# Opening of a two-layer expert kernel: silu of row 1 through tanh, the gelu table loaded earlier, transfers reordered, 11 warm-up matmuls for 14

## The chip, the cores and the metric

The kernel runs on one core of a Trainium2 chip. The metric is device time in microseconds (us) of one execution, lower is better. The engines are TensorE (PE, with its weight loads as PEld), VectorE (DVE), ScalarE (ACT), GpSimd (POOL) and SyncE (SP), which here only issues transfers.

## The reference

Eight rows (batch entries) of 256 positions x 128 features pass through two layers. `cond_8` (8 x 8) picks the experts of each row.

```
expert = argmax(cond_8, axis=-1)
up     = x @ W_up[expert].T + b_up ;  gate = x @ W_gate[expert].T + b_gate
x      = x + (silu(up) * gate) @ W_down[expert].T + b_down          # layer 0, hidden 256

mlp(x, g, u, d) = (gelu_tanh(x @ g) * (x @ u)) @ d                  # hidden 512
w, sel = top_2(softmax(cond_8)) , normalised
x      = x + sum_k w_k * mlp(x, skill[sel_k]) + mlp(x, shared)      # layer 1
```

All data are float32.

## The kernel before

**Tiling.** A row is one 128 x 256 tile (features on partitions). Layer 0 of a row is two chunks of 128 hidden units for up and two for gate, then two accumulated matmuls down. Layer 1 of a row is six steps: two for the shared MLP, two for the first expert, two for the second (`k` = 0, 1, 2). A step computes 256 hidden units: gate and up products into one PSUM bank each, gelu on ScalarE, the product on VectorE, and the product down into `out1_ps`. Steps are numbered through the kernel, n = 6 b + s.

**Split products.** Except for rows 0 and 1 in layer 0, each float32 product is made of three matmuls on values split in two parts, a rounded one (`_hi`) and its rest (`_lo`): `product3` (L723 to L729) does w_hi x m_hi, w_lo x m_hi, w_hi x m_lo. So each weight piece has to be rounded (a CAST, here on ScalarE, in one case on VectorE) and subtracted (`rest_...`, mostly on GpSimd) before TensorE can use it. Rows 0 and 1 of layer 0 use plain float32 matmuls (`up0_first`, `gate0_first_rows`, `down0_first`, L743 to L766), each of which shows as two matmuls in the trace.

**Order.** The order on each engine is written out by hand, one program for each engine; semaphores tie them. There is no scheduler. The opening of each engine, ahead of the regular loop `layer1`, is:

- SP (L291 to L302): layer-0 weights of rows 0 and 1, the shared MLP in two loads (`SHARED_LOADS`, 512 and 1024 columns), first expert of row 0 (1536 columns in one load), x of rows 2 and 3, layer-0 weights of row 2, second expert of row 0, and so on. ScalarE issues the load of x of rows 0 and 1.
- TensorE (L860 to L880): 14 matmuls on zeros (`keep_warm`), row 0 of layer 0, up and gate of row 1 of layer 0, step 0, step 1, `down0_first(1)`, then `layer1`, whose step s issues up and gate of step s + 2, then down of step s; after step 1 it has `up0(2)` (layer 0 of row 2).
- ScalarE (L521 to L533): Exp with its table load; a dummy Silu that loads silu's table (L524); silu of row 0; rounding of shared piece 0; silu of row 1; a dummy gelu that loads gelu's table (L528); rounding of the first expert's piece 0 (L513), of shared piece 2 (L518); gelu of step 0; the first expert's piece 1; then `layer1`. From row 2 on, the silu of layer 0 is made as tanh on ScalarE (L450, bias halved by `halve_bias` on GpSimd), sigmoid = 0.5 tanh + 0.5 (L362 on GpSimd, L596 on VectorE for row 2) and (up + bias) x sigmoid on VectorE (L604); tanh needs no table other than gelu's in this program.
- VectorE (L704 to L716): softmax, `product0(0)`, `residual0(0)`, rounding and rest of x1 of row 0, rounding and rest of shared piece 1 (L566, L571), `product0(1)` (L617), the product of step 0 (L653), then `layer1`.
- GpSimd (L391 to L400): rest of shared piece 0 (L330), of the first expert's piece 0 (L342), of shared piece 2, of the first expert's piece 1, bias and weights of row 2 (L355, L324), second expert (L336).

**A tile that sits apart.** The split hidden values of a step go to a ring of three tiles, except in the steps named in `APART` = (1, 5, 11, 23), which use one tile pair `h1_hi_apart`, `h1_lo_apart` in another region of SBUF (`slot`, L171).

Of the kernel before, what the change touches and what calls it, by code (L numbers as in the profile page):

```python
# [42 lines left out]
SHARED_LOADS = ((0, DOWN1 // 2), (DOWN1 // 2, W1))  # L43
# [6 lines left out]
UP_RING = 3  # L50
LAG = 2
APART = (1, 5, 11, 23)
# [13 lines left out]
WARM = 14  # L66
# [3 lines left out]
def program(nc, x_t, cond, w0_packed, w1_packed, shared_packed, out_t):  # L70
    ctx = ExitStack()
    with ctx:
# [82 lines left out]
        def up0_at(b, c):  # L155

            if b == 0:
                return chunk((up0_ps, gate1_ps[0])[c], c)
            return chunk(gate1_ps[1] if b == 1 else up0_ps, c)

        def gate0_at(b, c):

            if b < AHEAD:
                return chunk(up1_ps[2] if b else (gate0_ps, up1_ps[1])[c], c)
            return chunk(gate0_ps, c)
# [25 lines left out]
        shared_loaded = [sem(f"shared_loaded{n}") for n in range(len(SHARED_LOADS))]  # L191
        w1_loaded = [[sem(f"w1_loaded{k}_{j}") for j in range(2)] if k else None for k in range(MLPS)]
        routed = sem("routed")
# [60 lines left out]
        @block.sync  # L254
        def _(sp):
            sp.dma_start(route_sb[:, :], cond.rearrange("(b e) -> b e", e=E)).then_inc(route_loaded, 16)
            sp.dma_start(cond_sb[:, :, :].rearrange("p b e -> p (b e)"),
                         cond.partition_broadcast(P)).then_inc(cond_loaded, 16)

            def load_shared(n):  # L260
                lo, hi = SHARED_LOADS[n]
# [36 lines left out]
            load1(0, 2)  # L298
            load_x(2)
            load1(1, 1)  # L300
            load0(AHEAD + 1)
            load1(1, 2)  # L302
            for b in range(B):
                if b + 2 < B:
                    load1(b + 2, 1)
                if b:
                    store(b - 1)
                if b + 2 < B:
                    load1(b + 2, 2)
                if b + 2 + AHEAD < B:  # L310
                    load0(b + 2 + AHEAD)
            store(B - 1)
            sp.wait_ge(stored, 16 * B)


        @block.gpsimd
        def _(pool):
# [40 lines left out]
            def sigmoid(b):  # L358

                pool.wait_ge(tanh0_done, b - AHEAD + 1)  # L360
                pool.wait_ge(silu0_done, b - AHEAD)
                nc.gpsimd.tensor_scalar(sigmoid0[:, :], tanh0[:, :], 0.5, 0.5, ALU.mult, ALU.add  # L362
                                        ).then_inc(sigmoid0_done, 1)
# [42 lines left out]
        def _(act):  # L406
# [29 lines left out]
            def silu(b):  # L436


                act.wait_ge(w0_loaded[b], 16)
                for c in range(C0):  # L440
                    act.wait_ge(up0_first_ready, C0 * b + (C0 if b else c + 1))
                    nc.scalar.activation(chunk(silu0[b], c), up0_at(b, c), ACT.Silu,  # L442
                                         bias=bias0(b, c)).then_inc(silu0_first, 1)

            def half_tanh(b):

                act.wait_ge(bias0_ready, b - AHEAD + 1)
                act.wait_ge(up0_ready, b - AHEAD + 1)
# [61 lines left out]
            def round_w1_first(n):  # L510
                lo, hi = W1_FIRST[n]
                act.wait_ge(w1_loaded[1][0], 16)
                nc.scalar.copy(w1_hi[1][:, lo:hi], w1_raw[1][0][:, lo:hi]).then_inc(w1_hi_first[n], 1)  # L513

            def round_shared(n):
                lo, hi = SHARED_PIECES[n]
                act.wait_ge(shared_loaded[1 if n else 0], 16)
# [21 lines left out]
        def _(dve):  # L539
# [54 lines left out]
            def sigmoid(b):  # L594
                dve.wait_ge(tanh0_done, b - AHEAD + 1)
# [4 lines left out]
            def silu(b):  # L600
                if b > AHEAD:
                    dve.wait_ge(sigmoid0_done, b - AHEAD)
                for c in range(C0):
                    ins = nc.vector.scalar_tensor_tensor(chunk(silu0[0], c), up0_at(b, c), bias0(b, c),  # L604
# [3 lines left out]
            def product0(b):  # L608

                if b >= AHEAD:  # L610
                    dve.wait_ge(gate0_ready, b - AHEAD + 1)
                    dve.wait_ge(silu0_done, b - AHEAD + 1)
                for c in range(C0):
                    if b < AHEAD:
                        dve.wait_ge(gate0_first, b * C0 + c + 1)
                        dve.wait_ge(silu0_first, b * C0 + c + 1)
                    nc.vector.scalar_tensor_tensor(chunk(h0_at(b), c), gate0_at(b, c), bias0(b, C0 + c),  # L617
                                                   chunk(silu0[b if b < AHEAD else 0], c),
# [92 lines left out]
            round_shared(1)  # L711
            rest_shared(1)
            product0(1)
# [8 lines left out]
        def _(pe):  # L722
# [20 lines left out]
            def up0_first(b):  # L743

                pe.wait_ge(w0_loaded[b], 16)
                for c in range(C0):
                    cols = slice(UP0 + c * P, UP0 + (c + 1) * P)
                    nc.tensor.matmul(up0_at(b, c), raw0(b)[:, cols], row(x, b), start=True, stop=True  # L748
                                     ).then_inc(up0_first_ready, 1)
# [43 lines left out]
            def up1(n, b, s, first=False):  # L793
# [52 lines left out]
            def layer1(b, first=False, with0=True, last=False):  # L846

                for s in range(STEPS):
# [26 lines left out]
            pe.wait_ge(silu0_first, AHEAD * C0)  # L875
            up1(1, 0, 1)
            down0_first(1)
# [48 lines left out]
```

## Time and profile before

| | |
|---|---|
| median of 3 runs | 130.03 us (129.86 to 130.57) |
| the profiled execution's own time | 129.63 us |
| its span on the core | 127.7 us |
| TensorE busy | 122.8 us, 96% of the span |
| ScalarE busy | 99.9 us, 78% |
| VectorE / GpSimd busy | 90.7 us, 71% / 86.3 us, 68% |
| chain that ended last | PE 90%, ACT 5%, DVE 2%, issue 1% |
| DMA | 18.85 MB, mean 148 GB/s |

The profile is one execution. Shares are of the span. The chain that ended last is followed back from the last instruction to what released it each time; busy time of an engine off that chain costs nothing by itself. The difference between own time and span, 1.9 us, lies around the span.

### The profile page before, as it was taken

Reading aid. Unit: us, or ns where it says so; the run is one execution under the profiler, and the core shown is the slowest. Engines: PE = TensorE matmul, PEld = TensorE weight load, DVE = VectorE, ACT = ScalarE, POOL = GpSimd, SP = SyncE. Lnnn points to the kernel's source line nnn. Section 1 sums busy time; section 2 is a strip of 40 time slices with the busy share of each in tenths; the row PEclk is TensorE's granted clock in tenths of the full one; section 3 lists DMA queues with packets and bytes.
Section 4 is the critical chain, followed back from the end, with each engine's and each line's share of the span. In section 5 each row is a group of like instructions: output and inputs, shape, how many; then the busy total and the mean of one; then the engine's idle time right before and its main releaser. Section 6 shows DMA issues by size and latency. Waiting matters only on the chain.

```text
span 127.7 us, 2832 instructions
## 1 busy us (share of the span) xinstructions
PE 122.8 (96%) x1010; PEld 119.6 (94%) x1010; DVE 90.7 (71%) x177; ACT 99.9 (78%) x186; POOL 86.3 (68%) x74
## 2 busy tenths in 40 slices
PE   4999989999999999999999999999999999999991
PEld 4769889999999999999999999999999999999991
DVE  3547596799549976499539976499539975758591
ACT  4445999999779985999779985998769965985660
POOL 0003499999986995599776995599665972597000
PEclk9999999999999999999999999999999999999999
DMA  2599997197287017910595018500590010001001
GB/s 89 146 347 349 416 419 305 33 271 300 57 291 303 33 21 283 286 73 0 173 299 190 1 22 291 228 0 0 142 382 15 5 44 3 0 0 41 5 0 41
DMA packets 5502, 18.85 MB, mean 148 GB/s; under 512 B 752, under 2 KB 1776, under 8 KB 5488
## 3 DMA queue, kind: packets, MB, share of 16 engines
q1 hardware_dynamic: 5344, 18.41, 41.6%
q10 hardware_dynamic: 144, 0.26, 0.6%
q8 instruction: 8, 0.13, 0.5%
q14 instruction: 6, 0.05, 0.1%
HBM read 17.62 MB, written 1.05 MB: 146 GB/s over the span
## 4 chain that ended last, share of the span: by engine, by line
PE 90%; ACT 5%; DVE 2%; issue 1%; ACTq 0%; DVEq 0%
PE up_ps L725 10%; PE up_ps L726 10%; PE up_ps L729 10%; PE gate_ps L725 9%; PE gate_ps L726 9%; PE gate_ps L729 9%; PE out_ps L725 9%; PE out_ps L729 9%; PE out_ps L726 9%; PE out_ps L865 4%; ACT silu L442 1%; ACT L528 1%; PE out_ps L764 1%; ACT w_hi L513 1%; ACT gelu_h L463 1%; PE gate_ps L748 1%
## 5 line engine op out<-in xcount | busy, mean ns | idle before, releaser
L336 POOL TENSOR_TENSOR w_lo<-w_raw,w_hi 128x512 fp32r<-128x512 f32 (+1 forms) x31 | 56.4, 1844 | 10.7 <-ACT w_hi L434 10.4
L649 DVE SCALAR_TENSOR_TENSOR up_ps<-gelu_h,mix,up_ps 128x512 f32<-128x512 f32 x31 | 23.3, 753 | 23.2 <-PE up_ps L729 22.2
L463 ACT ACTIVATE gelu_h<-gate_ps 128x512 f32<-128x512 f32 (+1 forms) x49 | 28.8, 590 | 10.8 <-PE gate_ps L729 10.5
L725 PE MATMUL gate_ps<-x_hi,w_hi 128*128 128x256 f32 x107 | 29.8, 278 | 0.0
L726 PE MATMUL up_ps<-x_hi,w_lo 128*128 128x256 f32 x107 | 29.6, 276 | 0.0
L726 PE MATMUL gate_ps<-x_hi,w_lo 128*128 128x256 f32 x107 | 29.6, 276 | 0.0
L725 PE MATMUL up_ps<-x_hi,w_hi 128*128 128x256 f32 x107 | 29.6, 276 | 0.0
L729 PE MATMUL gate_ps<-x_lo,w_hi 128*128 128x256 f32 x107 | 29.6, 276 | 0.0
L729 PE MATMUL up_ps<-x_lo,w_hi 128*128 128x256 f32 x107 | 29.6, 276 | 0.0
L665 DVE TENSOR_TENSOR h_lo<-up_ps,h_hi 128x512 fp32r<-128x512 f32 x43 | 29.4, 684 | 0.1
L434 ACT CAST w_hi<-w_raw 128x512 fp32r<-128x512 f32 (+1 forms) x31 | 26.0, 844 | 2.1 <-PE out_ps L729 2.1
L470 ACT CAST h_hi<-up_ps 128x512 fp32r<-128x512 f32 x43 | 25.1, 583 | 0.4 <-DVE up_ps L649 0.4
L725 PE MATMUL out_ps<-h_hi,w_hi 128*128 128x256 f32 x88 | 24.5, 278 | 0.4 <-DVE h_lo L665 0.4
L729 PE MATMUL out_ps<-h_lo,w_hi 128*128 128x256 f32 x88 | 24.5, 278 | 0.0
L726 PE MATMUL out_ps<-h_hi,w_lo 128*128 128x256 f32 x88 | 24.3, 276 | 0.0
L725 PEld LDWEIGHTS gate_ps<-x_hi,w_hi 128*128 128x128 f32 x107 | 20.1, 188 | 0.6 <-POOL w_lo L342 0.4
L725 PEld LDWEIGHTS up_ps<-x_hi,w_hi 128*128 128x128 f32 x107 | 20.1, 188 | 0.0
L729 PEld LDWEIGHTS up_ps<-x_lo,w_hi 128*128 128x128 f32 x107 | 20.1, 188 | 0.0
L729 PEld LDWEIGHTS gate_ps<-x_lo,w_hi 128*128 128x128 f32 x107 | 20.1, 188 | 0.0
L726 PEld LDWEIGHTS up_ps<-x_hi,w_lo 128*128 128x128 f32 x107 | 20.1, 188 | 0.0
L726 PEld LDWEIGHTS gate_ps<-x_hi,w_lo 128*128 128x128 f32 x107 | 20.1, 188 | 0.0
L725 PEld LDWEIGHTS out_ps<-h_hi,w_hi 128*128 128x128 f32 x88 | 16.5, 188 | 0.7 <-issue 0.6
(103 smaller groups left out, 194.2 us busy)
## 6 DMA issues: line engine op xcount, KB each, us to landing
w_raw<-w SPq DMA_DIRECT2D x16, 768.0 KB, 5.7
w_raw<-w SPq DMA_DIRECT2D x8, 386.5 KB, 6.0
out_t<-x SPq DMA_DIRECT2D x8, 128.0 KB, 4.4
w_raw<-shared SPq DMA_DIRECT2D x1, 512.0 KB, 5.7
x<-x_t SPq DMA_DIRECT2D x1, 512.0 KB, 8.5
x<-x_t ACTq DMA_DIRECT2D x1, 256.0 KB, 2.5
w_raw<-shared SPq DMA_DIRECT2D x1, 256.0 KB, 4.3
x<-x_t SPq DMA_DIRECT2D x1, 256.0 KB, 7.1
```

The source lines that it names most:

```text
L336: nc.gpsimd.tensor_tensor(w1_lo[k][:, lo:hi], w1_raw[k][odd][:, lo:hi], w1_hi[k][:, lo:hi].bitcast(F32), ALU.subtract).then_inc(w1_split[k ...
L434: nc.scalar.copy(w1_hi[k][:, lo:hi], w1_raw[k][odd][:, lo:hi]).then_inc(w1_hi_done, 1)
L442: nc.scalar.activation(chunk(silu0[b], c), up0_at(b, c), ACT.Silu, bias=bias0(b, c)).then_inc(silu0_first, 1)
L463: nc.scalar.activation(gelu_h[s % H_RING][:, cols], gate1_ps[s % GATE_RING][:, cols], ACT.Gelu_apprx_tanh).then_inc(gelu_done, 1)
L470: nc.scalar.copy(h_hi[slot(n)][:, cols], h_at(s, parts)[:, cols]).then_inc(h_hi_done, 1)
L513: nc.scalar.copy(w1_hi[1][:, lo:hi], w1_raw[1][0][:, lo:hi]).then_inc(w1_hi_first[n], 1)
L649: ins = nc.vector.scalar_tensor_tensor(h_at(s, parts)[:, cols], gelu_h[r][:, cols], mix[:, bass.ds(b * TOP_K + k - 1, 1)], up, ALU.mult, A ...
L665: nc.vector.tensor_tensor(h_lo[r][:, cols], h_at(s, parts)[:, cols], h_hi[r][:, cols].bitcast(F32), ALU.subtract).then_inc(h_lo_done, 1)
L725: nc.tensor.matmul(out, w_hi, m_hi, start=start, stop=False)
L726: nc.tensor.matmul(out, w_lo, m_hi, start=False, stop=False)
L729: return nc.tensor.matmul(out, w_hi, m_lo, start=False, stop=stop)
L865: nc.tensor.matmul(out1_ps[:, :], zeros_w[:, :], zeros_m[:, :], start=True, stop=True)
```

## The change

Seven edits, all in the opening:

1. `WARM` 14 -> 11: three matmuls on zeros fewer.
2. SP issues layer-0 weights of row 0, shared piece 0, layer-0 weights of row 1, shared piece 1, the first expert's columns 0 to 512, shared piece 2, the first expert's remaining columns, and then as before. So shared comes in three loads for two and the first expert in two for one.
3. ScalarE loads gelu's table right behind the rounding of shared piece 0, rounds shared piece 1 (VectorE did), and computes tanh for row 1 where it computed silu.
4. GpSimd gets `halve_bias(1)` and `sigmoid(1)` ahead of the first expert's rest; VectorE gets `silu(1)` ahead of `product0(1)` and loses the rounding of shared piece 1.
5. `down0_first(1)` on TensorE moves from ahead of step 2's up and gate to behind them.
6. Up and gate of row 1 go to PSUM banks `up0_ps` and `gate0_ps`, so that the waits of step 1 for silu and of step 2 for `h0_done` go.
7. `APART` (1, 5, 11, 23) -> (5, 11, 23, 35).

```diff
-SHARED_LOADS = ((0, DOWN1 // 2), (DOWN1 // 2, W1))
-APART = (1, 5, 11, 23)
+APART = (5, 11, 23, 35)
-WARM = 14
+WARM = 11
...
+            def load1_first():
+                sp.wait_ge(routed, 1)
+                expert = sp.value_load(top_i[0:1, 0:1], min_val=0, max_val=E - 1)
+                w, cut = w1_packed[bass.ds(expert, 1), :, :].rearrange("e p n -> (e p) n"), DOWN1 // 2
+                sp.dma_start(w1_raw[1][0][:, 0:cut], w[:, 0:cut]).then_inc(w1_first_loaded, 16)
+                load_shared(2)
+                sp.dma_start(w1_raw[1][0][:, cut:W1], w[:, cut:W1]).then_inc(w1_loaded[1][0], 16)
...
             load0(0)
+            load_shared(0)
             load0(1)
-            load_shared(0)
             load_shared(1)
-            load1(0, 1)
+            load1_first()
             load_x(1)
...
             rest_shared(0)
+            halve_bias(1)
             pool.wait_ge(shared_split[1], 1)
+            sigmoid(1)
             rest_w1_first(0)
...
             silu(0)
             round_shared(0)
-            silu(1)
             nc.scalar.activation(table_out[:, 1:2], table_in[:, :], ACT.Gelu_apprx_tanh)
+            round_shared(1)
+            half_tanh(1)
             round_w1_first(0)
...
             rest_x1(0)
-            round_shared(1)
             rest_shared(1)
+            silu(1)
             product0(1)
...
-                    if ready is up1_ready and n == UP_RING - 1:
-                        pe.wait_ge(h0_done, AHEAD * C0)
...
                         up1((b + 1) * STEPS + ahead - STEPS, b + 1, ahead - STEPS)
+                    if first and s == 0:
+                        down0_first(1)
                     down1(b * STEPS + s, b, s, first, HALF if last and s == STEPS - 1 else 1)
...
             up1(0, 0, 0, first=True)
-            pe.wait_ge(silu0_first, AHEAD * C0)
             up1(1, 0, 1)
-            down0_first(1)
             layer1(0, first=True)
```

ScalarE, from the silu of row 0 to gelu of step 0, before (a row names line, operation, output<-input, size and the semaphores it waits for):

```order
L442 ACTIVATE silu_0<-gate_ps,w_raw 128x256 [waits up0_first_ready]
L518 CAST w_hi<-w_raw_0 128x512 [waits shared_loaded0]
L442 ACTIVATE silu_1<-gate_ps,w_raw 128x256 [waits up0_first_ready,w0_loaded1]
L442 ACTIVATE silu_1<-gate_ps,w_raw 128x256 [waits up0_first_ready]
L528 ACT_TABLE_LOAD
L528 ACTIVATE table_out<-table_in 128x1
L513 CAST w_hi<-w_raw_0 128x512 [waits w1_loaded1_0]
L518 CAST w_hi<-w_raw_0 128x512 [waits shared_loaded1]
L463 ACTIVATE gelu_h_0<-gate_ps 128x512 [waits gate1_ready]
```

The same stretch now:

```order
L450 ACTIVATE silu_0<-gate_ps,w_raw 128x256 [waits up0_first_ready]
L526 CAST w_hi<-w_raw_0 128x512 [waits shared_loaded0]
L535 ACT_TABLE_LOAD
L535 ACTIVATE table_out<-table_in 128x1
L526 CAST w_hi<-w_raw_0 128x512 [waits shared_loaded1]
L458 ACTIVATE tanh<-up_ps,half_bup 128x256 [waits up0_ready,bias0_ready]
L458 ACTIVATE tanh<-up_ps,half_bup 128x256
L521 CAST w_hi<-w_raw_0 128x512 [waits w1_first_loaded]
L526 CAST w_hi<-w_raw_0 128x512 [waits shared_loaded2]
L471 ACTIVATE gelu_h_0<-gate_ps 128x512 [waits gate1_ready]
```

The table load stands ahead of everything that belongs to row 1, and tanh has taken silu's place behind it.

GpSimd, from its first subtraction on, before:

```order
L330 TENSOR_TENSOR w_lo<-w_raw_0,w_hi 128x512 [waits shared_hi_done0]
L342 TENSOR_TENSOR w_lo<-w_raw_0,w_hi 128x512 [waits w1_hi_first0,shared_split1]
L330 TENSOR_TENSOR w_lo<-w_raw_0,w_hi 128x512 [waits shared_hi_done2]
L342 TENSOR_TENSOR w_lo<-w_raw_0,w_hi 128x512 [waits w1_hi_first1]
L355 TENSOR_SCALAR half_bup<-w_raw 128x2 [waits w0_loaded2]
```

and now:

```order
L335 TENSOR_TENSOR w_lo<-w_raw_0,w_hi 128x512 [waits shared_hi_done0]
L360 TENSOR_SCALAR half_bup<-w_raw 128x2 [waits w0_loaded1]
L368 TENSOR_SCALAR sigmoid<-tanh 128x512 [waits tanh0_done,shared_split1]
L347 TENSOR_TENSOR w_lo<-w_raw_0,w_hi 128x512 [waits w1_hi_first0]
L335 TENSOR_TENSOR w_lo<-w_raw_0,w_hi 128x512 [waits shared_hi_done2]
L347 TENSOR_TENSOR w_lo<-w_raw_0,w_hi 128x512 [waits w1_hi_first1]
L360 TENSOR_SCALAR half_bup<-w_raw 128x2 [waits w0_loaded2]
```

The sigmoid of row 1 now stands ahead of the first expert's rest, and waits for VectorE's `shared_split1` and ScalarE's tanh.

## Rows read from the trace of the kernel before

**Rows 1.** Chain of waits, 11 to 14 us: start us, us, engine and what.
```profile
12.11 1.28 ACT L528
...
13.41 0.20 ACT table_out L528
...
13.62 0.62 ACT w_hi L513
```
**Rows 2.** Timeline of PE and PEld: start us, us, engine, line, operation, [idle before, releaser].
```profile
2.21 2.34 PE L865 MATMUL out_ps<-zeros_m,zeros_w 128*128 128x512 f32 x5
...
6.35 0.87 PE L865 MATMUL out_ps<-zeros_m,zeros_w 128*128 128x512 f32 x3
...
7.05 0.59 PE L748 MATMUL up_ps<-x,w_raw 128*128 128x256 f32 x2
...
15.72 0.19 PEld L725 LDWEIGHTS gate_ps<-x_hi,w_hi 128*128 128x128 f32 x1 [0.41 <-POOL w_lo L342]
...
17.80 0.36 PE L725 MATMUL out_ps<-h_hi,w_hi 128*128 128x256 f32 x1 [0.44 <-DVE h_lo L665]
...
22.19 0.19 PEld L725 LDWEIGHTS gate_ps<-x_hi,w_hi 128*128 128x128 f32 x1 [0.20 <-POOL w_lo L336]
```
**Rows 3.** Timeline of ACT, 8 to 23 us.
```profile
8.12 0.47 ACT L442 ACTIVATE silu<-gate_ps,w_raw 128x256 f32<-128x256 f32 x1
...
11.25 0.84 ACT L442 ACTIVATE silu<-gate_ps,w_raw 128x256 f32<-128x256 f32 x2 [1.27 <-PE gate_ps L748]
...
16.15 0.58 ACT L470 CAST h_hi<-up_ps 128x512 fp32r<-128x512 f32 x1
...
18.40 1.60 ACT L434 CAST w_hi<-w_raw 128x1024 fp32r<-128x1024 f32 x2
...
22.22 0.85 ACT L450 ACTIVATE tanh<-up_ps,half_bup 128x256 f32<-128x256 f32 x2
```
**Rows 4.** Timeline of DVE, 11 to 16 us.
```profile
11.51 0.42 DVE L638 TENSOR_TENSOR x_lo<-x,x_hi 128x256 fp32r<-128x256 f32 x1
...
12.31 0.69 DVE L571 TENSOR_TENSOR w_lo<-w_raw,w_hi 128x512 fp32r<-128x512 f32 x1
12.92 0.87 DVE L617 SCALAR_TENSOR_TENSOR h_first<-up_ps,w_raw,silu 128x256 f32<-128x256 f32 x2
15.36 0.70 DVE L653 TENSOR_TENSOR up_ps<-gelu_h,up_ps 128x512 f32<-128x512 f32 x1 [1.57 <-ACT gelu_h L463]
```
**Rows 5.** POOL: line L362 (ns min/median/max), and its timeline from 19.7 us.
```profile
L362 POOL TENSOR_SCALAR sigmoid<-tanh x5: 623/623/625, 37.4 to 94.6; 128x512 f32<-128x512 f32 x5
...
19.73 5.09 POOL L336 TENSOR_TENSOR w_lo<-w_raw,w_hi 128x1024 fp32r<-128x1024 f32 x3
```
**Rows 6.** SP's issues, then DMA view of single issues: KB, us from issue to landing.
```profile
3.50 1.49 SPq L275 DMA_DIRECT2D w_raw<-w  x2
...
9.50 0.35 SPq L283 DMA_DIRECT2D w_raw<-w  x1
...
w_raw<-w SPq DMA_DIRECT2D x1, 386.5 KB, 2.9
...
w_raw<-w SPq DMA_DIRECT2D x1, 386.5 KB, 4.1
...
w_raw<-w SPq DMA_DIRECT2D x1, 768.0 KB, 7.6
```
**Rows 7.** Stretch: us, busy (count) of PE, PEld, DVE, ACT, POOL, clock, DMA share, GB/s.
```profile
11.70:15.70 4.00, 4.00 (x30) 3.52 (x28) 2.40 (x6) 3.96 (x9) 1.31 (x2) 1.00 1.01 406
```
**Rows 8.** Timeline of PE, first and last row of two unbroken stretches.
```profile
22.41 0.28 PE L726 MATMUL gate_ps<-x_hi,w_lo 128*128 128x256 f32 x1
...
25.71 0.28 PE L729 MATMUL up_ps<-x_lo,w_hi 128*128 128x256 f32 x1
...
26.69 0.28 PE L725 MATMUL gate_ps<-x_hi,w_hi 128*128 128x256 f32 x1
...
30.09 0.28 PE L725 MATMUL out_ps<-h_hi_apart,w_hi 128*128 128x256 f32 x1
```

More of the change, by code:

```diff
@@ L155, in up0_at @@
         def up0_at(b, c):
[L157 to L159 removed]
+            return chunk((up0_ps, gate1_ps[0])[c] if b == 0 else up0_ps, c)
         def gate0_at(b, c):
[L163 to L165 removed]
+            return chunk((gate0_ps, up1_ps[1])[c] if b == 0 else gate0_ps, c)
         def out0_at(b):
@@ L190, in program @@
         w0_loaded = [sem(f"w0_loaded{j}") for j in range(W0_RING)]
-        shared_loaded = [sem(f"shared_loaded{n}") for n in range(len(SHARED_LOADS))]
+        shared_loaded = [sem(f"shared_loaded{n}") for n in range(len(SHARED_PIECES))]
         w1_loaded = [[sem(f"w1_loaded{k}_{j}") for j in range(2)] if k else None for k in range(MLPS)]
+        w1_first_loaded = sem("w1_first_loaded")
         routed = sem("routed")
@@ L260, in load_shared @@
             def load_shared(n):
-                lo, hi = SHARED_LOADS[n]
+                lo, hi = SHARED_PIECES[n]
                 sp.dma_start(w1_raw[0][0][:, lo:hi], shared_packed[:, lo:hi]).then_inc(shared_loaded[n], 16)
@@ L358, in sigmoid @@
             def sigmoid(b):
-                pool.wait_ge(tanh0_done, b - AHEAD + 1)
-                pool.wait_ge(silu0_done, b - AHEAD)
+                pool.wait_ge(tanh0_done, b)
+                if b > AHEAD:
+                    pool.wait_ge(silu0_done, b - 1)
                 nc.gpsimd.tensor_scalar(sigmoid0[:, :], tanh0[:, :], 0.5, 0.5, ALU.mult, ALU.add
@@ L440, in silu @@
                 for c in range(C0):
-                    act.wait_ge(up0_first_ready, C0 * b + (C0 if b else c + 1))
+                    act.wait_ge(up0_first_ready, c + 1)
                     nc.scalar.activation(chunk(silu0[b], c), up0_at(b, c), ACT.Silu,
@@ L445, in half_tanh @@
             def half_tanh(b):
-                act.wait_ge(bias0_ready, b - AHEAD + 1)
-                act.wait_ge(up0_ready, b - AHEAD + 1)
+                act.wait_ge(bias0_ready, b)
+                act.wait_ge(up0_ready, b)
                 for c in range(C0):
@@ L594, in sigmoid @@
             def sigmoid(b):
-                dve.wait_ge(tanh0_done, b - AHEAD + 1)
+                dve.wait_ge(tanh0_done, b)
                 nc.vector.tensor_scalar(sigmoid0[:, :], tanh0[:, :], 0.5, 0.5, ALU.mult, ALU.add
@@ L600, in silu @@
             def silu(b):
-                if b > AHEAD:
-                    dve.wait_ge(sigmoid0_done, b - AHEAD)
+                if b != AHEAD:
+                    dve.wait_ge(sigmoid0_done, b - (b > AHEAD))
                 for c in range(C0):
-                    ins = nc.vector.scalar_tensor_tensor(chunk(silu0[0], c), up0_at(b, c), bias0(b, c),
+                    ins = nc.vector.scalar_tensor_tensor(chunk(silu0[b == 1], c), up0_at(b, c), bias0(b, c),
                                                          chunk(sigmoid0, c), ALU.add, ALU.mult)
@@ L608, in product0 @@
             def product0(b):
+                if b:
+                    dve.wait_ge(silu0_done, b)
                 if b >= AHEAD:
                     dve.wait_ge(gate0_ready, b - AHEAD + 1)
-                    dve.wait_ge(silu0_done, b - AHEAD + 1)
                 for c in range(C0):
@@ L615, in product0 @@
                         dve.wait_ge(gate0_first, b * C0 + c + 1)
-                        dve.wait_ge(silu0_first, b * C0 + c + 1)
+                    if b == 0:
+                        dve.wait_ge(silu0_first, c + 1)
                     nc.vector.scalar_tensor_tensor(chunk(h0_at(b), c), gate0_at(b, c), bias0(b, C0 + c),
-                                                   chunk(silu0[b if b < AHEAD else 0], c),
+                                                   chunk(silu0[b == 1], c),
                                                    ALU.add, ALU.mult).then_inc(h0_done, 1)
@@ L747, in up0_first @@
                     cols = slice(UP0 + c * P, UP0 + (c + 1) * P)
-                    nc.tensor.matmul(up0_at(b, c), raw0(b)[:, cols], row(x, b), start=True, stop=True
-                                     ).then_inc(up0_first_ready, 1)
+                    last = nc.tensor.matmul(up0_at(b, c), raw0(b)[:, cols], row(x, b), start=True, stop=True)
+                    if b == 0:
+                        last.then_inc(up0_first_ready, 1)
+                if b:
+                    last.then_inc(up0_ready, 1)
             def gate0_first_rows(b):
```

8 lines of the change are left out of this document (2 added, 6 removed).

## The prediction

> **What bounds the kernel now.** I read the page first: TensorE is busy 96% of the span and makes up 90% of the chain that ended last, while ScalarE, VectorE and GpSimd stand at 78%, 71% and 68%. After some 26 us TensorE runs without a gap, so the end moves only if TensorE starts earlier or loses fewer gaps in the opening. The timeline of TensorE shows where these are [rows 2]: the reader is to see row 0's first matmul at 7.05 us, right behind the warm-ups, and then three waits, 0.41 us at 15.72 for GpSimd, 0.44 at 17.80 for VectorE, 0.20 at 22.19 for GpSimd. There is a fourth hesitation between 25.71 and the next stretch [rows 8]. The chain of waits then tells what stood behind them: between 12.11 and 13.62 us it lies on ScalarE, in the load of gelu's table and its dummy activation [rows 1], with silu of row 1 ahead of it, which had made ScalarE idle 1.27 us [rows 3]. The three waits are echoes of that: everything on ScalarE from 12.11 to about 23 is back to back, and GpSimd and VectorE take their work from it.
>
> **Row 0 starts earlier.** Three warm-ups less: the last ones start 0.23 us apart (6.35, 6.58, 6.82, then 7.05) [rows 2], so the eleventh would hand over at 6.35, 0.70 us earlier. But row 0's weights, issued at 3.50, land 2.9 us later, at 6.40 [rows 6], and a weight load comes first, one more 0.23: 6.63, and I take 6.70 for the hop of the semaphore. Gain 0.35 us. The best case is 0.42. The worst: shared piece 0 (256 KB) now is issued right behind these weights, and nothing was for 1.14 us (1.49 less 0.35 [rows 6]). If it held them up by its full bytes at 406 GB/s [rows 7], that is 0.63 us, and row 0 would start 0.28 us later than before. I take a value near the good end, since the piece stands behind them in the same queue. The clock: five warm-ups from 2.21 on take 2.34 us, the three from 6.35 on 0.87 [rows 2], the first at the 1.2 GHz level and the others at 2.4, while the granted clock reads 1.00 [rows 7]. The rise lies before the twelfth, so the eleven reach it; I book nothing.
>
> **ScalarE.** Silu of row 0 ends at 8.59 [rows 3], now 8.24. The rounding of shared piece 0 takes 0.62 (as in [rows 1]) and can start when the piece is there: 6.40 + 0.63 = 7.0 at best, and 8.74 at worst, when the second transfer of before landed (4.64 + 4.1 [rows 6]). So it ends between 8.9 and 9.4. Load and dummy take 1.51 (12.11 to 13.62 [rows 1]): done by 10.4 to 10.9, in time in which ScalarE had stood idle. Rounding shared piece 1 adds 0.62 here, and then tanh waits for row 1's up products: 11.25 - 0.35 = 10.90 [rows 3]. Tanh is priced as the two of row 2, 0.85 against silu's 0.84 [rows 3]: equal. It ends at 11.8, or at 12.4 at worst.
>
> **VectorE and GpSimd, the new chain.** The rest of x1 starts at 11.51 - 0.35 = 11.16 and takes 0.42, then the rest of shared piece 1 0.69 [rows 4]: 12.2 to 12.3. GpSimd's sigmoid waits for both this and tanh; five rows give it 0.62 [rows 5]: done at 12.9. What is queued behind that wait on GpSimd is the first expert's piece 0. It takes 1.27 (a quarter of the 5.09 us for 2048 columns [rows 5]), so is done at 14.2, where TensorE, 0.35 earlier throughout, is through with step 1 at 14.33: the wait at 15.72 is gone. VectorE then has silu of row 1, two operations priced as product0's two, 0.87, product0 itself 0.87, and the product of step 0, 0.70 [rows 4]: 12.9 + 0.05 + 0.87 + 0.87 + 0.70 = 15.4. ScalarE's rounding of that product began at 16.15 [rows 3] and now can at 15.4: 0.75 to 0.8 us earlier. VectorE's rounding of shared piece 1, which ScalarE took over, leaves the chain; that is already in the 12.2.
>
> **TensorE behind it.** Step 2's twelve matmuls from 14.33 at 0.118 (3.30 us for 28 intervals, [rows 8]) end at 15.75. The moved `down0_first(1)` has its input at 14.7 and takes four matmuls of some 0.22 (two in 0.43 counts from start to start at 7.05 [rows 2]): 16.7. Down of step 0 needs rounding and rest of step 0's product: 15.4 + 0.58 [rows 3] + 0.68 = 16.7 (a rest of 512 columns as in [rows 4]). So the wait at 17.80 goes as well, and this down starts 1.1 us earlier.
>
> **What is late next.** ScalarE ran unbroken from 16.15 to the second expert's rounding at 18.40 [rows 3]; that now starts at 17.6. Its data landed at 9.50 + 7.6 = 17.1 [rows 6], half a microsecond before. GpSimd's subtraction, which stood behind its own queue until 19.73 [rows 5], starts when the 1024 columns are rounded, 17.6 + 1.1 = 18.7. So step 4's products on TensorE move from 22.19 to 21.2, 1.0 us earlier, still behind a wait of 0.2 to 0.3. Tanh of row 2 at 22.22 [rows 3] and what VectorE makes of it move by 0.8 to 1.0, and set the last hesitation at 25.8. Between the two I take 0.9. SP issues two transfers more ahead of the second expert (some 0.4 us each, and the queue is several us ahead of the data): nothing. The tile set apart leaves step 1 and comes to step 35: six matmuls at 0.118 for 0.113 each way [rows 8], 0.03 against 0.03, nothing.
>
> **The sum.** 129.63 - 0.9 = 128.7 us for the profiled execution; that one lies 0.4 below the median of the runs, and against 130.03 it is **129.1 us**. A difference of 0.5%, 0.65 us, is about what a measurement of this kernel can tell from no change.
>
> **Rivals.**
>
> *Row 0's weights come late.* Shared piece 0 delays them by up to 0.63 us. For it: the second transfer of before, with two close behind it, took 4.1 us to land where the first took 2.9 [rows 6]. Against: it also had the first ahead of it. The gain shrinks from 0.9 to 0.27: 129.8, within 0.5%.
>
> *Transfers in more pieces cost.* A load of 386.5 KB alone takes 2.9 us [rows 6], its bytes at 406 GB/s 0.95: 1.95 us do not scale with size. If the two additional transfers each put this into the queue, the second expert would land at 21.0 where 17.6 is wanted, 3.4 us late: 130.03 - 0.9 + 3.4 = 132.5. It decides from 0.5 us of delay on. Against: in 11.70 to 15.70 the engines were at a share of 1.01 and moved 406 GB/s [rows 7], with several transfers ending in it, so the fixed part is hidden behind the next one's bytes. The Trainium skill, SBUF — State Buffer, section "The DMA setup-cost knee", says that every transfer pays some 2 us whatever its size, and that one should join transfers into the largest one; that speaks against this change, and by it alone the number would be this rival's.
>
> *TensorE falls into its slower pitch and stays there.* The same kind of matmul came every 0.118 us from 22.41 to 25.71 and every 0.113 from 26.69 to 30.09 (30 intervals) [rows 8]. The first began behind a wait, the second some matmuls behind another, so a wait seems to draw which one holds. The new waits fall elsewhere. If the slower one holds behind the last hesitation (now at 24.9), it costs 4.1% of the time it lasts: 0.2 us until the set-apart tile of step 5 at about 29, and, if such a tile doesn't end it, 0.8 until step 11 (about 44), 1.9 until step 23 (about 72), 4.2 to the end. The result is 129.3, 129.9, 131.0 or 133. It is slower than before by over 0.65 us from 38 us of it on. Against: the four executions of before (129.63 to 130.57) lie within 0.94 us, so none can hold a slow stretch of over 23 us that another lacks.
>
> **How the numbers follow.** Forecast 0.60; weights late 0.20; pieces 0.05; slower pitch 0.12, half of it beyond step 11; that the switch or the new chain through GpSimd holds things up by some 0.5 us elsewhere 0.03. Faster by over 0.5%: 0.60. Within: 0.20 + 0.06 + 0.03 = 0.29. Slower: 0.05 + 0.06 = 0.11. The range: at best all the waits named go (1.05 us) and row 0 gains 0.42, 1.5 in all, against 129.63 128.2; upward I go to 130.4, which holds weights late and the shorter of the slow stretches.
>
> **What would show it.** The profile of the changed kernel is to have: row 0's first matmul at 6.7; gelu's table loaded between about 9 and 10.3; tanh of row 1 near 10.9; GpSimd's sigmoid near 12.3; step 2's matmuls right behind step 1's, near 14.3; first down near 16.7; the second expert's first matmul near 21.2; and from 26 us on a pitch of 0.113. It would be wrong if row 0 starts at 7.0 or later, if shared piece 1 or the weights of row 1 land after 11, if ScalarE waits for the second expert, or if six matmuls take 0.71 us where before they took 0.68.

## The result, and the profile after

| | before | changed |
|---|---|---|
| median (range) of 4 runs each | 130.0 us (129.86 to 130.57) | 128.63 us (128.43 to 128.74) |
| ratio, 95% interval | | 0.9899 [0.9875, 0.9923] |
| the profiled execution / its span | 129.63 / 127.7 us | 128.72 / 126.8 us |
| chain that ended last | in the table of before | PE 91%, DMA 4%, DVE 1%, ACT 1% |

Faster by 1.0%, by more than the 0.5% that a measurement can tell from no change. The two profiled executions lie 0.91 us apart, the medians 1.37; both differences are taken up below. The ratios, here and in the experiments, leave out executions more than 1.5% above the fastest of the same kernel: three of e12 and three of e7, so that e7 has no ratio.

The timeline of TensorE after the change (start us, us, engine, line, operation, idle time before and its releaser) stands against [rows 2] and [rows 8]:

```profile
1.62 4.96 PE L874 MATMUL out_ps<-zeros_m,zeros_w 128*128 128x512 f32 x11 [1.62 <-DVE zeros_m L551]
6.85 0.67 PE L754 MATMUL up_ps<-x,w_raw 128*128 128x256 f32 x2 [0.28 <-DMA w_raw<-w]
7.36 0.59 PE L754 MATMUL gate_ps<-x,w_raw 128*128 128x256 f32 x2
...
14.59 0.28 PE L731 MATMUL gate_ps<-x_hi,w_hi 128*128 128x256 f32 x1
...
16.71 0.44 PE L731 MATMUL out_ps<-h_hi,w_hi 128*128 128x256 f32 x1
...
24.81 0.39 PE L731 MATMUL out_ps<-h_hi,w_hi 128*128 128x256 f32 x1
...
25.62 0.28 PE L731 MATMUL gate_ps<-x_hi,w_hi 128*128 128x256 f32 x1
...
29.16 0.28 PE L731 MATMUL out_ps<-h_hi_apart,w_hi 128*128 128x256 f32 x1
...
30.57 0.28 PE L731 MATMUL gate_ps<-x_hi,w_hi 128*128 128x256 f32 x1
```

The waits of 0.41, 0.44 and 0.20 us in [rows 2] have no row here any more: between 9.04 and 24.81 us no matmul waits for another engine by over 0.2 us. Step 2 (14.59) follows right behind step 1, the first product down (16.71) is 1.09 us earlier than its 17.80 before. From 25.62 to 30.57 there are 42 matmuls, 0.118 us apart; only behind the tile set apart (29.16) do they come 0.113 apart. The hesitation ahead of 24.81 is the last one of the opening; in the kernel before it stood 1.08 us later:

```profile
25.89 0.39 PE L725 MATMUL out_ps<-h_hi,w_hi 128*128 128x256 f32 x1
```

ScalarE's timeline against [rows 1] and [rows 3], with the table load now between silu of row 0 and tanh of row 1:

```profile
8.36 0.61 ACT L526 CAST w_hi<-w_raw 128x512 fp32r<-128x512 f32 x1
8.99 1.28 ACT L535 ACT_TABLE_LOAD   x1
10.28 0.20 ACT L535 ACTIVATE table_out<-table_in 128x1 f32<-128x1 f32 x1
...
11.16 0.84 ACT L458 ACTIVATE tanh<-up_ps,half_bup 128x256 f32<-128x256 f32 x2
11.89 0.62 ACT L521 CAST w_hi<-w_raw 128x512 fp32r<-128x512 f32 x1
...
15.25 0.59 ACT L478 CAST h_hi<-up_ps 128x512 fp32r<-128x512 f32 x1 [0.56 <-DVE up_ps L659]
...
17.51 1.59 ACT L442 CAST w_hi<-w_raw 128x1024 fp32r<-128x1024 f32 x2
```

The first expert's piece 0 is rounded at 11.89 where it was at 13.62 [rows 1], 1.73 us earlier. Only half of that arrives at the rounding of step 0's product (15.25 for 16.15), since that now waits for VectorE, which works through the new chain. The same timeline of VectorE and of GpSimd, against [rows 4] and [rows 5]:

```profile
10.73 0.29 DVE L640 CAST x_hi<-x 128x256 fp32r<-128x256 f32 x1
...
11.39 0.68 DVE L575 TENSOR_TENSOR w_lo<-w_raw,w_hi 128x512 fp32r<-128x512 f32 x1
12.82 0.88 DVE L608 SCALAR_TENSOR_TENSOR silu<-up_ps,w_raw,sigmoid 128x256 f32<-128x256 f32 x2 [0.74 <-POOL sigmoid L368]
```
```profile
12.16 0.62 POOL L368 TENSOR_SCALAR sigmoid<-tanh 128x512 f32<-128x512 f32 x1 [1.67 <-DVE w_lo L575]
12.75 1.29 POOL L347 TENSOR_TENSOR w_lo<-w_raw,w_hi 128x512 fp32r<-128x512 f32 x1
...
18.65 5.10 POOL L341 TENSOR_TENSOR w_lo<-w_raw,w_hi 128x1024 fp32r<-128x1024 f32 x3 [0.43 <-ACT w_hi L442]
```

GpSimd's sigmoid is put down to VectorE's rest of shared piece 1, which ended at 12.07; tanh ended at 12.00, so the two came nearly together. The first expert's rest follows at once, and the second expert's starts at 18.65 instead of 19.73 [rows 5].

### The profile page after: what moved, and what is told of

It reads as the page before. It is cut to its first block, busy times and chain, and to the rows that moved or that the text cites. A ratio compares the mean times of both kernels' runs of the same rounds, so it can differ in the third digit from the quotient of the medians.

```text
span 126.8 us, 2832 instructions
## 1 busy us (share of the span) xinstructions
PE 122.1 (96%) x1007; PEld 119.0 (94%) x1007; DVE 90.4 (71%) x178; ACT 100.3 (79%) x187; POOL 87.2 (69%) x76
## 4 chain that ended last, share of the span: by engine, by line
PE 91%; DMA 4%; DVE 1%; ACT 1%; SPq 1%; issue 1%; ACTq 0%
PE up_ps L732 11%; PE up_ps L735 11%; PE up_ps L731 11%; PE gate_ps L731 10%; PE gate_ps L732 10%; PE gate_ps L735 10%; PE out_ps L731 9%; PE out_ps L735 9%; PE out_ps L732 9%; DMA w_raw<-w 3%; PE up_ps L754 1%; DMA route_sb<-cond 1%; PE out_ps L773 1%; PE up_ps L773 1%; PE gate_ps L763 1%; ACT silu L450 1%
```

## The experiments

Twelve kernels in three groups, each group with runs of the kernel before on the same chip (medians 129.76, 129.9, 129.93 us). Ratios are to those.

| kernel | median us (runs) | ratio, 95% | profiled execution, us |
|---|---|---|---|
| e1 changed kernel again | 129.0 (8) | 0.9929 [0.9903, 0.9954] | 129.03 |
| e2 14 warm-ups | 129.03 (7) | 0.9933 [0.9906, 0.996] | 129.36 |
| e3 shared piece 0 issued later | 128.66 (6) | 0.9911 [0.9882, 0.9941] | 128.67 |
| e4 first tile at step 3 | 128.8 (9) | 0.9927 [0.99, 0.9954] | 128.81 |
| e5 changed, no tile apart | 132.13 (4) | 1.0177 [1.0134, 1.0221] | 131.79 |
| e7 before, no tile apart | 133.38 (4) | none | 133.41 |
| e8 only the transfers | 129.95 (12) | 0.9996 [0.9973, 1.0018] | 130.21 |
| e9 only tanh and the table | 130.1 (12) | 1.0017 [0.9993, 1.0041] | 130.47 |
| e6 before, 11 warm-ups | 129.78 (12) | 0.9993 [0.997, 1.0016] | 129.81 |
| e10 first expert in one piece | 129.63 (12) | 0.9981 [0.9962, 1.0] | 129.51 |
| e11 e3 with earlier tiles | 128.71 (6) | 0.9912 [0.9884, 0.994] | 128.73 |
| e12 8 warm-ups | 130.36 (12) | 1.0003 [0.996, 1.0045] | 130.44 |

### The change taken apart

**Only the transfers (e8).** The kernel before, with the new order and cut of the loads:

```
-            load0(1)
             load_shared(0)
+            load0(1)
             load_shared(1)
-            load1(0, 1)
+            load1_first()
...
```

`load1_first` issues half of the first expert, shared piece 2, and the other half; the lines left out are `load1_first` itself and the semaphores that ScalarE's roundings wait for.

> The kernel before with the new order and cut of the transfers alone (14 warm-ups, silu of row 1 on ScalarE, gelu's table behind it). Theory (ScalarE's order with the table behind silu of row 1 holds the opening): gelu's table still loads from 12.1 us, first rounding of the expert at 13.6, the waits at 15.7 and 17.8 stay, 0.0 to 0.2 us faster than before. Rival (the late landing of the first expert at 13.6 held it): 0.5 us or more faster.

Measured: 0.9996, no change. ScalarE's timeline in it:

```profile
11.60 0.84 ACT L451 ACTIVATE silu<-gate_ps,w_raw 128x256 f32<-128x256 f32 x2 [2.17 <-PE gate_ps L757]
12.46 1.28 ACT L537 ACT_TABLE_LOAD   x1
```

The data are there early, and ScalarE idles 2.17 us in one piece with nothing that it may do. Before it idled nearly as long, but in two pieces, 0.78 us for shared piece 0 (row under e6) and 1.27 for row 1's products [rows 3]. The load of the table still stands behind silu of row 1, and TensorE's wait for VectorE (0.42 at 18.02) with it. Its first transfer was issued at 4.08 instead of 3.50, because the routing data landed later in that execution, so its own early times are 0.3 to 0.6 late; the median over twelve runs doesn't hang on that.

**Only tanh and the table (e9).** The changed kernel with the loads, the warm-ups and the tiles of before:

```
-WARM = 11
+WARM = 14
-APART = (5, 11, 23, 35)
+APART = (1, 5, 11, 23)
...
             load0(0)
-            load_shared(0)
             load0(1)
+            load_shared(0)
             load_shared(1)
-            load1_first()
+            load1(0, 1)
...
```

> The kernel before with tanh for row 1, the earlier table load and the moved work on GpSimd, VectorE and TensorE, but with the transfers as before (shared piece 0 behind row 1's weights, landing at 9.3; the first expert whole, landing at 13.6), 14 warm-ups and the old places of the set-apart tile. Theory (both parts are needed): the table load starts at 10.0 instead of 9.0, the first expert's rounding waits until 13.6, GpSimd's rest of it ends near 15.0 to 15.5, and the wait of TensorE at 15.7 stays in part: 0.2 to 0.6 us faster than before. Rival (the tanh part alone carries the gain): 0.8 us or more faster.

Measured: 1.0017, no change either, where 0.2 to 0.6 us of gain were expected. Its ScalarE:

```profile
10.30 0.62 ACT L527 CAST w_hi<-w_raw 128x512 fp32r<-128x512 f32 x1 [1.24 <-DMA w_raw<-shared]
10.93 1.28 ACT L536 ACT_TABLE_LOAD   x1
...
12.85 0.84 ACT L459 ACTIVATE tanh<-up_ps,half_bup 128x256 f32<-128x256 f32 x2
```

With the old order of loads shared piece 0 is late, the table behind it comes at 10.93 instead of 8.99, tanh at 12.85 instead of 11.16, and step 0's product is rounded at 16.92: later than in the kernel before (16.15 [rows 3]). Neither part brings a gain that these intervals show, and with both and 14 warm-ups (e2, further down) the ratio is 0.9933 [0.9906, 0.996]: the gain needs the two together.

Two things bear on that. Both profiles, e8's and e9's, also fell into the slower pitch of TensorE at row 3's first matmuls (35.8 and 36.1 us) and left it at the set-apart tile of step 11 (44.99 and 45.38), some 10 us or 0.4 us of time, which the profiles of before and of the changed kernel don't have. How many of the twelve executions had it isn't known, so a part could be worth a few tenths more than its ratio says. The opening alone is free of this: the last hesitation, at 25.89 before and 24.81 in the changed kernel, stands at 26.12 in e8 (whose routing data were 0.58 late) and at 26.50 in e9. And e2 differs from e8 and e9 together in the places of the tiles too, which no run changed alone in the kernel before; but before, e8 and e9 all run in the faster pitch from 47 us on, but for a tile's own matmuls, so a tile at step 35 had no slow stretch to end there.

**The first expert in one transfer (e10).**

```
-                sp.dma_start(w1_raw[1][0][:, 0:cut], w[:, 0:cut]).then_inc(w1_first_loaded, 16)
                 load_shared(2)
-                sp.dma_start(w1_raw[1][0][:, cut:W1], w[:, cut:W1]).then_inc(w1_loaded[1][0], 16)
+                sp.dma_start(w1_raw[1][0][:, :], w).then_inc(w1_loaded[1][0], 16)
...
```

> The changed kernel with the first expert in one transfer (1536 columns) behind shared piece 2; the order of the others stays. Theory (the half piece is wanted at 11.9 us and would now land with the whole at 13.6): ScalarE waits from 12 to 13.6 us ahead of the expert's first rounding, GpSimd ends its rest at 15.5 instead of 14.0, TensorE waits 0.9 us at 14.6, and the kernel is 0.6 to 1.0 us slower than the changed one. Rival (slack behind it takes this up, or the cut costs as much as it gives): within 0.2 us of the changed kernel.

Measured: 129.63 us, where the changed kernel and its near relatives gave 128.6 to 129.0: 0.6 to 1.0 us given back. Rows of its ScalarE and of its TensorE:

```profile
11.05 0.84 ACT L457 ACTIVATE tanh<-up_ps,half_bup 128x256 f32<-128x256 f32 x2
13.51 0.62 ACT L520 CAST w_hi<-w_raw 128x512 fp32r<-128x512 f32 x1 [1.62 <-DMA w_raw<-w]
```
```profile
15.54 0.39 PE L730 MATMUL gate_ps<-x_hi,w_hi 128*128 128x256 f32 x1 [0.90 <-POOL w_lo L346]
```

ScalarE has the time (tanh at 11.05) but waits 1.62 us for the data, and TensorE pays 0.90 of it at step 2. Most of the gain hangs on the cut: without it 0.9981 [0.9962, 1.0] is left.

**The kernel before with 11 warm-ups (e6).** `WARM = 14` became `WARM = 11`, nothing else.

> The kernel before with 11 warm-ups and nothing else changed. Theory (TensorE's clock rises and row 0's weights land at their own times, so the three warm-ups delay row 0 by some 0.4 us, but what waits at 15.7 to 22.2 us hangs on gelu's table and the first expert's landing at 13.6): row 0 starts near 6.8, the wait at 15.7 grows, and the end comes 0.0 to 0.3 us earlier than before. Rival (all of the earlier start reaches the end): 0.35 us or more.

Measured: 0.9993, no change, though row 0's first matmul stood at 6.79 (7.05 before). Again two rows, of its ScalarE and its TensorE:

```profile
10.42 0.62 ACT L518 CAST w_hi<-w_raw 128x512 fp32r<-128x512 f32 x1 [2.02 <-DMA w_raw<-shared]
```
```profile
12.69 0.36 PE L735 MATMUL gate_ps<-x_hi,w_hi 128*128 128x256 f32 x1 [0.85 <-POOL w_lo L330]
```

The earlier start runs into a wait for shared piece 0, so this profile doesn't say what 11 warm-ups would give without it. This shows something that the one profile of before could not: there that piece was rounded at 9.36 (the row is below), here at 10.42, in e9 at 10.30, in e7 at 10.91, all with the old order of loads. The profiled execution of before had drawn an early landing. In the nine profiles with the new order and 11 or 14 warm-ups ScalarE takes it up at 8.28 to 9.12, behind its own silu, never behind the transfer (shared piece 1 was waited for by 0.39 us in e4 and 0.22 in e11). That is a second thing that the new order buys, and it fits the larger gain in the medians (1.37 us) than between the two profiles (0.91); that it is the whole difference wasn't shown. The slow stretch of e8 and e9, if executions of before have it too, would serve as well.

Kernel before, ScalarE:

```profile
9.36 0.62 ACT L518 CAST w_hi<-w_raw 128x512 fp32r<-128x512 f32 x1 [0.78 <-DMA w_raw<-shared]
```

### Row 0's start

**The changed kernel again (e1),** no edit, for the spread.

> The changed kernel again, as the yardstick of this call. All theories: ratio to before 0.988 to 0.992 (128.4 to 128.8 us), row 0's first matmul near 6.85 us, six matmuls in 0.71 us from 25 to 29 us and in 0.68 behind the set-apart tile of step 5.

Measured: 129.0 us, ratio 0.9929, just outside the 0.988 to 0.992 expected, for the first comparison's 0.9899; the intervals overlap.

**14 warm-ups in the changed kernel (e2).** `WARM = 11` became `WARM = 14`.

> The changed kernel with 14 warm-ups again. Theory (the weights of row 0, landing at 6.71 us in the changed kernel, set its start, so the three warm-ups only gave back what the weights took): row 0's first matmul at 7.05, 0.1 us later at row 0's end, and the end of the kernel 0.1 us later, no more. Rival (the warm-ups are worth the 0.35 us of the forecast): 0.3 us or more slower than the changed kernel.

**8 warm-ups (e12).** `WARM = 11` became `WARM = 8`.

> The changed kernel with 8 warm-ups. Theory (from 11 on the weights, not the warm-ups, set row 0's start, so fewer give nothing, and TensorE stands idle for 1.6 us before row 0): row 0 starts at 6.8 as with 11; if the clock has not risen by then its matmuls run at the 1.2 GHz level, row 0 ends up to 0.9 us later and the time is 0.2 to 1.0 us more than the changed kernel's. Rival (the clock rises all the same): the same time as with 11.

TensorE's first rows of e1, e2 and e12:

```profile
1.62 5.06 PE L874 MATMUL out_ps<-zeros_m,zeros_w 128*128 128x512 f32 x11 [1.62 <-DVE zeros_m L551]
6.76 1.05 PE L754 MATMUL up_ps<-x,w_raw 128*128 128x256 f32 x2
7.65 0.59 PE L754 MATMUL gate_ps<-x,w_raw 128*128 128x256 f32 x2
```
```profile
1.62 6.23 PE L874 MATMUL out_ps<-zeros_m,zeros_w 128*128 128x512 f32 x14 [1.62 <-DVE zeros_m L551]
7.68 0.59 PE L754 MATMUL up_ps<-x,w_raw 128*128 128x256 f32 x2
```
```profile
1.62 3.78 PE L874 MATMUL out_ps<-zeros_m,zeros_w 128*128 128x512 f32 x8 [1.62 <-DVE zeros_m L551]
6.88 1.19 PE L754 MATMUL up_ps<-x,w_raw 128*128 128x256 f32 x2 [1.49 <-DMA w_raw<-w]
7.87 1.06 PE L754 MATMUL gate_ps<-x,w_raw 128*128 128x256 f32 x2
8.72 1.06 PE L763 MATMUL gate_ps<-x,w_raw 128*128 128x256 f32 x2
```

In e1 row 0's first pair takes 0.89 us to the next (7.65 less 6.76), in the changed kernel's profile 0.51. The clock still stood at the 1.2 GHz level when it began. In e12 row 0's pairs come 0.85 us apart from the second on, twice the 0.43 of the kernel before (7.05 [rows 2] to the row below): the whole row at 1.2 GHz. Its warm-ups, 0.47 us each, never left that level, and 1.49 us of idleness followed. The windows view of e12 (columns as in [rows 7]) reads a granted clock of 1.00 all the while:

```profile
6.90:10.40 3.50, 3.50 (x8) 2.48 (x8) 0.70 (x3) 1.89 (x4) 0.38 (x1) 1.00 0.91 234
```

Kernel before, TensorE:

```profile
7.48 0.59 PE L748 MATMUL gate_ps<-x,w_raw 128*128 128x256 f32 x2
```

The moment of the rise differs from execution to execution. With 14 warm-ups the second pair stood at 7.48 (before), 8.12 (e2), 7.38 (e7) and 7.95 (e9), mean 7.73; with 11 at 7.36 (the changed kernel's first profile), 7.65 (e1), and 7.27 to 7.35 in six others (e3, e4, e5, e6, e10, e11), mean 7.35; e8, whose weights were issued 0.58 late, is left out. So three warm-ups less give 0.38 us on average (four profiles that spread over 0.74 us against eight), and only 0.12 in the pair of profiles compared. At the end of the kernel it doesn't show: e1 and e2 have medians of 129.0 and 129.03, with intervals about 0.5% wide, so a gain of 0.4 us there is neither shown nor excluded. Eight are too few: 130.36 against e11's 128.71 in the same group, 1.65 us more, where 0.2 to 1.0 was expected. TensorE begins row 0's down products at 10.44 us in e12 and at 9.04 in the changed kernel, which is 1.4 us of it. Two of e12's twelve executions took 128.59 and 128.63, the others 130.19 to 131.0; what those two had otherwise wasn't recorded.

**Shared piece 0 issued later (e3).** It is put behind the reading of the expert's number for row 1, 0.6 us later (4.48 for 3.88):

```
-            load_shared(0)
-            load0(1)
+            load0(1, lambda: load_shared(0))
```

`load0` calls it between its `value_load` and its `dma_start`.

> The changed kernel, but SP issues shared piece 0 behind the read of row 1's expert number, some 0.75 us later, and right ahead of row 1's weights, whose issue stays where it is. Theory (the piece right behind row 0's weights held them up by 0.3 us): the weights land 2.9 us after issue again, at 6.4, row 0 starts at 6.6 to 6.7, and the end comes 0.1 to 0.2 us earlier than in the changed kernel. Rival (the landing at 3.2 is scatter between executions): the landing stays at 3.2 and nothing moves. Danger: shared piece 0 lands after 8.4 and ScalarE waits for it.

Row 0's weights landed 3.16 us after their issue, against 3.21 in the changed kernel, whose chain of waits has the row

```profile
3.50 3.21 DMA w_raw<-w
```

With the piece 0.98 us behind it instead of 0.38 it is no faster: the 2.9 us of [rows 6] was an early one, and the other profiles show 3.1 to 3.3 whatever follows, e6, e7 and e9 with the old order among them (3.2 each). The piece behind delays nothing that can be seen. The median, 128.66, can't be told from e4's 128.8 or e1's 129.0.

### The pitch and the tile set apart

**The first tile at step 3 (e4).** `APART = (5, 11, 23, 35)` became `(3, 11, 23, 35)`.

> The changed kernel with the set-apart tile in step 3 where it was in step 5. Theory (a wait can leave TensorE in the slower pitch of 0.118 us, and the matmuls that read the set-apart tile bring it back): six matmuls take 0.71 us only until down of step 3 at 24.8, and 0.68 from 25.5 on, 0.15 us faster than the changed kernel. Rival (the end of the slower pitch at 29 us had nothing to do with the tile): slower pitch from 24.8 to 29 as before, or until the tile of step 11, up to 0.6 us slower.

TensorE in e4:

```profile
25.02 0.39 PE L731 MATMUL out_ps<-h_hi_apart,w_hi 128*128 128x256 f32 x1
...
26.20 0.28 PE L731 MATMUL gate_ps<-x_hi,w_hi 128*128 128x256 f32 x1
```

The faster pitch (0.113) begins some 1.1 us behind the tile here, as it does behind the tile at 29.16 in the changed kernel. That the tile did it isn't shown by this run, though: it stands right behind a wait, and in the kernel before, e5, e8, e9 and e10 the same wait was followed by the faster pitch with no tile near. A tile in the midst of the faster pitch gives the same picture, eight steps of some 0.118 us from matmul to matmul and then 0.113 again, as e10 has it:

```profile
29.91 0.28 PE L730 MATMUL out_ps<-h_hi_apart,w_hi 128*128 128x256 f32 x1
...
30.86 0.28 PE L734 MATMUL up_ps<-h_lo,w_hi 128*128 128x256 f32 x1
```

What speaks for the tile are the slow stretches that ran up to one: behind 25 us there are eight such in the fourteen profiles, in the changed kernel, e1, e2, e3, e6 and e12 up to the tile of step 5, in e8 and e9 up to that of step 11. Each ended there, and none ended anywhere else. In the median e4 is not to be told from the others of its group.

**No tile at all (e5, e7).** `APART = ()`, in the changed kernel and in the kernel before.

> The changed kernel with no set-apart tile at all. Theory (only such a tile ends the slower pitch that the wait at 24.8 us draws): six matmuls take 0.71 us from 25 us to the end, 4.1% of 98 us or 4.0 us more than the changed kernel, 132.7 us, over 2% slower than before. Rival (the slower pitch ends by itself soon): within 0.3 us of the changed kernel.

> The kernel before with no set-apart tile. In its profile the stretch from 26.7 us on was in the fast pitch without the help of a tile. Theory (the pitch is drawn anew by each wait, so the kernel before holds the fast one only by its own waits): the profile reads 0.68 us for six matmuls from 26.7 on, and the time is that of before or 0.1 less, unless an execution draws the slower one, which then stays to the end and costs 4 us. Rival (the slower pitch is the rule without tiles): 4 us slower in every run.

e5: 132.13 us, 3.1 to 3.5 above the changed kernel. The timeline of TensorE in e5 (first and last row of the fast stretch and what follows) and the windows view from 37 to 67 us of the kernel before, e5 and e7, in this order:

```profile
34.27 0.28 PE L735 MATMUL out_ps<-h_lo,w_hi 128*128 128x256 f32 x1
34.39 0.32 PE L731 MATMUL up_ps<-x_hi,w_hi 128*128 128x256 f32 x1
34.55 0.28 PE L732 MATMUL up_ps<-x_hi,w_lo 128*128 128x256 f32 x1
```
```profile
37.00:67.00 30.00, 30.00 (x266) 30.00 (x266) 21.35 (x38) 25.63 (x50) 24.33 (x23) 1.00 0.51 169
```
```profile
37.00:67.00 30.00, 30.00 (x257) 30.00 (x256) 21.67 (x38) 24.79 (x48) 23.64 (x22) 1.00 0.47 164
```
```profile
37.00:67.00 30.00, 30.00 (x257) 30.00 (x256) 21.67 (x38) 24.73 (x47) 23.37 (x22) 1.00 0.49 167
```

TensorE is busy 30.00 of 30.00 us in all three, and does 266, 257 and 257 matmuls. Only the count tells. In e5 the wait at 24.7, which the expectation had named, was followed by the faster pitch. The slower one begins at a hesitation of 0.05 us, at row 3's first matmuls (34.39 to 34.55, where 0.11 is the rule), and holds for 92 us, to the end: at 0.1167 (30.00 / 257) for 0.1128 (30.00 / 266) that is 3.1 us, about all of the loss. e7's profile does the same from 36.0 us on. Of e7's four executions three took 133.35 to 133.61 and one 129.56, which wasn't profiled; it fits an execution that kept the faster pitch, so that which one holds seems to be drawn.

**Both (e11).** e3's loads with `APART = (3, 8, 14, 26)`.

> The best version that the theories give: the changed kernel with shared piece 0 issued behind the read of row 1's expert number, and the set-apart tile in steps 3, 8, 14 and 26, each right behind a place where profiles showed a wait or a hesitation (24.8 and 34 us). Theory: the slower pitch ends at 25 us, and where it is drawn again at 34 it ends at 37 instead of 43: 128.3 to 128.5 us, 0.1 to 0.3 less than the changed kernel. Rival (the places don't matter): the changed kernel's time.

Measured: 128.71 (0.9912), tile at 24.93, the faster pitch from 26.1 on, span 126.8. It is no better than the changed kernel. The tenths of a microsecond that an earlier tile might save are below what these runs tell, and this profile had no slow stretch at 34 us for the tile of step 8 to end.

## Why the prediction was right, point by point

- **The bound and the mechanism.** Right. The waits at 15.72, 17.80 and 22.19 went, and the new chain runs as it was laid out: sigmoid at 12.16 to 12.78 (forecast 12.3 to 12.9), the rounding of step 0's product at 15.25 (15.4), first product down at 16.71 (16.7), second expert's rounding at 17.51 (17.6) and its rest at 18.65 (18.7), step 4 at 21.11 (21.2, but with no wait that the timeline lists, where I had 0.2 to 0.3), last hesitation at 24.81 (24.9). TensorE ran at the slower pitch from 11.88 to 20.99 there, but for the plain products at 16.01, and so was itself no earlier than the data of step 4; in e2, at the faster pitch from 18 us on, it waits 0.22 us for GpSimd at that place. So the slower pitch seems to have cost nothing in the opening, whose end at 24.81 VectorE set. That it takes both halves is shown by e8 and e9 beside e2, and that it takes the cut by e10.
- **The table.** Right: load and dummy at 8.99 to 10.48, in idle time, and tanh's price equal to silu's (0.84). Tanh began at 11.16 for 10.90: the missing part of row 0's gain.
- **Row 0's start.** The term that was mis-sized in the profiled pair: 0.35 booked, 0.20 at the first matmul (6.85 for 7.05) and 0.12 at the first product of row 0's hidden units (8.50 for 8.62) measured. Two things were taken as fixed that are drawn: the landing (2.9 was an early one; 3.2) and the clock's rise. Over the twelve profiles (four with 14, eight with 11) the term is 0.38.
- **What made up for it.** The rounding of x on VectorE took 0.29 us where the kernel before has

```profile
10.85 0.63 DVE L634 CAST x_hi<-x 128x256 fp32r<-128x256 f32 x1
```

  I had carried 0.63 over. GpSimd's subtraction in before, then that and the cast in e9:

```profile
10.06 1.27 POOL L330 TENSOR_TENSOR w_lo<-w_raw,w_hi 128x512 fp32r<-128x512 f32 x1 [9.63 <-ACT w_hi L518]
```
```profile
10.99 1.27 POOL L336 TENSOR_TENSOR w_lo<-w_raw,w_hi 128x512 fp32r<-128x512 f32 x1 [10.56 <-ACT w_hi L527]
```
```profile
11.32 1.09 DVE L641 CAST x_hi<-x 128x256 fp32r<-128x256 f32 x1
```

  In before GpSimd's subtraction ran from 10.06 to 11.33 and this cast ended 0.15 us behind it; in e9 the subtraction ran to 12.26 and the cast, started at 11.32, took 1.09 and ended 0.15 behind that. In the twelve profiles in which the two don't overlap it takes 0.29 or 0.30. So the cast, in both, was not done before GpSimd was through. That the changed kernel's subtraction ended at 10.31, ahead of the cast, is the earlier shared piece 0 at work: 0.34 us that the forecast didn't have, against the 0.15 to 0.23 that row 0 fell short. By the Trainium skill, SBUF — State Buffer, section "Who interferes with whom", a cast or copy on VectorE can run in a mode that takes the port pair it shares with GpSimd, and whoever comes first keeps it for the whole instruction; the two pairs of rows agree.
- **The sum.** 0.9 forecast, 0.91 between the profiled executions, 1.37 and (e1) 0.76 between medians. That 0.91 meets 0.9 so closely is luck: row 0 gave 0.12 to 0.20 for 0.35, the cast gave 0.34 that wasn't booked, the last hesitation came 1.08 us earlier for 0.9, and the slower pitch behind it took 0.2 back. The changed kernel's median of 128.63 lies inside the range, 0.5 below the 129.1.
- **Weights late because of the shared piece.** The rival's mechanism found no support in e3, which moved the piece by only 0.6 us; a late landing of 0.3 us did come, but it comes without the piece too.
- **Transfers in more pieces cost.** Fell: ScalarE took up the second expert at 17.51 without a wait for its data, where this rival had it land at 21.0. e8, which adds the pieces and their order and nothing else, stands at 0.9996, and e10, with one transfer less, is slower than the changed kernel. The rule of the Trainium skill, SBUF — State Buffer, section "The DMA setup-cost knee", to join transfers, isn't borne out by these two runs. What counted was the landing of the piece needed first (rounded at 11.89 in two pieces, at 13.51 in one).
- **The slower pitch.** Behind the opening it came for 4.95 us (25.62 to 30.57), at 42 matmuls by 0.005, 0.2 us, and the tile of step 5 ended it, as the mildest case of that rival had it. The step "the tile set apart leaves step 1 and comes to step 35: nothing" priced only the tile's own six matmuls. That a kernel without tiles loses 3 us shows that tiles do more than cost. Their places matter if a tile is what ends a slow stretch, which the eight stretches above speak for and no run settles; here the one at step 5 came soon enough.

## What to carry to other kernels

Where an engine idles because its order of work holds it, and a transfer behind that is just as late, price the two edits together: each alone gave nothing that intervals of a quarter of a percent either way show, both 0.7 to 1.0%. Cut a transfer at the piece needed first and issue in the order of first need, then look in several profiles for which landing is stable; one profile shows one draw of landing, clock and pitch. When TensorE reads 100% busy, count its matmuls in a window before believing that it can't go faster.

## What the runs showed that I had not expected

- TensorE has two pitches for the same matmuls, 0.113 and 0.118 us, at a granted clock of 1.00. The slower one can hold for 92 us. The pitch changes at waits, at a hesitation of 0.05 us (e5), and in e8 and e9 with no hesitation over 0.02. All eight slow stretches that ran up to six matmuls reading another tile ended within 1.1 to 1.4 us of the first of them, and the two without a tile ahead ran to the end. Why a tile would do this stays open: none of these runs tells whether it is the tile's address, its bank or the break in the stream.
- The column of the granted clock reads 1.00 while matmuls run at the 1.2 GHz level (e12, 3.5 us of it). Only their pitch shows the level.
- With the old order of loads shared piece 0 is taken up at 9.36, 10.30, 10.42 or 10.91 us, with the new one it was there in time in all ten profiles. From issue to landing it took 4.3, 5.3, 5.4 and 5.8 us with the old order (before, e9, e6, e7) and 3.4 to 3.6 in the ten profiles with the new one, e12 among them: the order of issue sets not only the mean landing but its spread.
